# Score products of three softmax attentions as row tiles of 32 partitions, read straight from the key and query tiles

## The chip, the cores and the metric

One Trainium2 chip, all 8 NeuronCores, one launch. The input is 8 sequences of 512 tokens of width 128; each core takes one sequence, runs the same program and shares no data with the others. The time is device microseconds of the slowest core. Engines are named as in the profile: PE is TensorE's matmuls, PEld its weight loads, DVE VectorE, ACT ScalarE, POOL GpSimd, SP SyncE.

## What is computed

A chain of four attention blocks and four feed-forward blocks; each adds its input back and ends in a layer norm. The change touches three of the attentions, the ones with a softmax over 512 keys and 16 heads of 8 numbers each (the fourth, L1, is linear attention and isn't touched). Cut to what matters:

```python
# L0 (stage A0): causal, with a decay that grows with distance
scores = einsum('bhid,bhjd->bhij', Q, K) / sqrt(hd)
scores = where(causal_mask, -inf, scores) + decay
out    = einsum('bhij,bhjd->bhid', softmax(scores), V);  return out @ Wo.T + bo
# L2 (stage A2): queries from x, keys and values from inputs of their own, relu on q, k, v
score  = einsum('bhsd,bhtd->bhst', qh, kh) / sqrt(DH);   a = softmax(score) @ vh + queries
# L3 (stage A3): q and v with a low-rank update folded into the weights, then proj
attn   = softmax(einsum('bhnd,bhmd->bhnm', q, k) * ATTN_SCALE);  out = attn @ v
```

## The kernel before, in words

**Stages.** `program` runs nine stages one after the other: A0, M0, L1, F1, T1, A2, M2, A3, F3. A0, A2 and A3 are all built by `attention_stage` (L455). Stages meet at their ends: each needs the layer norm of the one before. So a stage's time adds to the whole.

**Operands of a head.** A head has 8 numbers, but occupies a block of 32 partitions: the 8 numbers in high and low parts, a row for the maximum, rows for the decay. Four heads make a group (`GH = 4`, `NG = 4` groups), and a group's keys `Kop[g]` and queries `Qop[g]` are tiles of 128 partitions x 512 tokens, head `hh` in partitions `32 hh` to `32 hh + 31` (`block(hh)`). To get the product of one head from a matmul over all 128 partitions, the kernel keeps for every group a second tile, `Kone[g]`, 128 x (4 heads x 512 tokens), in which the slice of head `hh` holds the head's 32 partitions of keys and zeros in the other 96. The zeros are set once (group 0 by DVE at L319, the others by POOL at L605). In every stage the keys are copied in: group 0 of A0 and A3 by ACT (L549, two heads) and DVE (L841, two heads), group 0 of A2 by DVE (L835, four casts), groups 1 to 3 by POOL (L624).

**The two kinds of score products.** For the softmax's maximum each head's scores are made with queries on the partitions: `rows(n)` (L691), one matmul of 128 queries x up to 512 keys into one of three PSUM banks `psR`, from which DVE takes the negated maximum (`maximum`, L866). There are 64 of these products per stage: n = (unit k, head hh), unit = (group g, 128 tokens u). When all 16 products of a group are done, PE turns the maxima (`turn_max`, L705), DVE adds them into `Qop[g]` (`take_max`, L872), and the scores are made again with keys on the partitions, now with the maximum subtracted: `columns(n)` (L720), 64 products into three banks `psC`. ACT takes the exponential (L588), and `weigh(k, half)` (L737) multiplies by the values: 4 heads x 2 passes, each a matmul on 32 columns of the array (`tile_position=(0, 32 hh)`). `turn_out` (L750), `copy_out` (ACT, L575) and `scale_out` (DVE, L878, L882) finish a group.

**The causal stage A0.** Each score product there is shorter (128 to 512 long, by u), and each is followed by a second matmul that adds the mask to its diagonal block: identity (bf16) times mask, 128 partitions, 128 long (L694 behind `rows`, L723 behind `columns`).

**What sets the order.** Every engine's program is written out by hand. On PE: the projections (L649, in A0 also the 2-partition matmul of the ramp, L653), `lower` (L664) and the first row products are interleaved; then row products run ahead up to number `LEAD`; then the main loop issues, for each n, `rows(n + LEAD)`, `columns(n)` and, every second head, a `weigh` of the unit before:

```python
    LEAD = NT * GH + GH            # L462: 20
...
                for n in range(HEADS):
                    if n + LEAD < HEADS:
                        rows(n + LEAD)
...
                    columns(n)
                    if hh % 2 and k:
                        weigh(k - 1, hh // 2)
```

When the row products are used up, the last `LEAD` column products run alone. `rows(n)` waits until DVE has taken maximum n - 3, `columns(n)` until ACT has taken exponential n - 3.

I call three parts of a stage the lead-in (up to the first column product), the main loop (to the last row product) and the tail.

Of the kernel before, what the change touches and what calls it, by code (L numbers as in the profile page):

```python
# [10 lines left out]
F32 = mybir.dt.float32  # L11
F32R = mybir.dt.float32r
# [270 lines left out]
class Globals:  # L283
# [3 lines left out]
    def __init__(self, nc, ctx):  # L287
# [9 lines left out]

        self.Kone = [m.sb(f"Kone{g}", [P, GH, T], F32R) for g in range(NG)]
        self.ramp, self.ramp_rows = m.sb("ramp", [2, 2, T], BF16), m.sb("ramp_rows", [2, 2, P], BF16)
# [15 lines left out]
    def clear(self, dve):  # L315

        dve.memset(self.rstd[:], 1.0)
        dve.memset(self.mv[:], 0.0).then_inc(self.made, 1)
        dve.memset(self.Kone[0][:].bitcast(F32), 0.0).then_inc(self.made, 1)  # L319

        dve.wait_ge(self.x_in, 16)
        dve.wait_ge(self.made, 2)

# [131 lines left out]
def attention_stage(nc, G, tag, wts, a=None, later=None, opening=False):  # L455
# [5 lines left out]

    LEAD = NT * GH + GH  # L462
    with ExitStack() as ctx:
# [4 lines left out]
        Qop, Kop = ([m.sb(f"{n}op{g}", [P, T], F32R) for g in range(NG)] for n in "QK")  # L468
        Kone = G.Kone
        if later:  # L470
# [7 lines left out]
        if not crossed:  # L478
# [8 lines left out]
            (m.sem(n) for n in ("projected", "whole_ready", "high_ready", "lowered", "op_ready"))  # L487
        keys_by_vector, keys_by_pool = m.sem("keys_by_vector"), m.sem("keys_by_pool")
        rows_made, maxed, max_turned, max_in = (m.sem(n) for n in ("rows_made", "maxed", "max_turned", "max_in"))
# [14 lines left out]
        def block(hh):  # L504
            return slice(BLOCK * hh, BLOCK * (hh + 1))

        with nc.Block() as program:
# [11 lines left out]
            def _(act):  # L519
# [21 lines left out]
                def take_operand(n):  # L541
                    g, s = tiles[n]
                    _, bias, ops, _ = sides[s]

                    act.wait_ge(lowered, n + 1)
                    if n == 0:

                        for hh in range(GH // 2):
                            last = act.activation(Kone[0][block(hh), hh, :], bank(0)[block(hh), :], ACT.Identity,  # L549
                                                  bias=bias[block(hh), g:g + 1])  # L550
                    else:
                        last = act.activation(ops[g][:], bank(n)[:], ACT.Identity, bias=bias[:, g:g + 1])  # L552
                    last.then_inc(op_ready, 1)

# [41 lines left out]
            def _(pool):  # L596
# [5 lines left out]
                pool.memset(VA[:, :, :, HD + 1:BLOCK], 0.0).then_inc(filled, 1)  # L602
                if opening:
                    for tile in Kone[1:]:
                        pool.memset(tile[:].bitcast(F32), 0.0).then_inc(filled, 1)  # L605

                    pool.wait_ge(filled, NG)

# [9 lines left out]

                pool.wait_ge(x_kept, 1)
                for g in range(1, NG):  # L620

                    pool.wait_ge(op_ready, 2 * g + 1)
                    for hh in range(GH):
                        pool.tensor_copy(Kone[g][block(hh), hh, :], Kop[g][block(hh), :]).then_inc(keys_by_pool, 1)  # L624

                        pool.wait_ge(keys_by_pool, GH * (g - 1) + hh + 1)
                if later:
# [4 lines left out]
            def _(pe):  # L632
# [24 lines left out]
                def lower(n):  # L657

                    if opening and n == 0:

                        pe.wait_ge(G.loaded, G.all_loaded)
                        pe.wait_ge(G.made, 5)
                    pe.wait_ge(high_ready, n + 1)
# [9 lines left out]
                def rows(n):  # L673
# [3 lines left out]
                    if u == 0 and hh == 0:  # L677

                        pe.wait_ge(op_ready, 2 * (g + 1))
                        if g:  # L680
                            pe.wait_ge(keys_by_pool, GH * g)
                        else:
                            pe.wait_ge(keys_by_vector, 1)
                    if n == 0:

                        pe.wait_ge(v_ready, 1)
                    elif n >= BANKS:

                        pe.wait_ge(maxed, n - BANKS + 1)
                    out = psR[n % BANKS]  # L690
                    mm = pe.matmul(out[:, 0:N], Qop[g][:, tokens(u)], Kone[g][:, hh, 0:N],  # L691
                                   start=True, stop=not causal, skip_group_check=True)
# [15 lines left out]
                def columns(n):  # L708
# [7 lines left out]
                    if n >= BANKS:  # L716

                        pe.wait_ge(exped, n - BANKS + 1)
                    out = psC[n % BANKS]
                    mm = pe.matmul(out[:, 0:N], Kone[g][:, hh, tokens(u)], Qop[g][:, lo:T],  # L720
                                   start=True, stop=not causal, skip_group_check=True)
# [86 lines left out]
            def _(dve):  # L808
# [22 lines left out]
                if crossed:  # L831
                    take_operand(0)
                    dve.wait_ge(op_ready, 1)
                    for hh in range(GH):
                        last = dve.tensor_copy(Kone[0][block(hh), hh, :], Kop[0][block(hh), :])  # L835
                    last.then_inc(keys_by_vector, 1)
                    take_operand(1)
                else:
                    dve.wait_ge(lowered, 1)
                    for hh in range(GH // 2, GH):  # L840
                        last = dve.tensor_scalar(Kone[0][block(hh), hh, :], psC[0][block(hh), :],  # L841
                                                 wts.kbias[block(hh), 0:1], None, ALU.add)
                    last.then_inc(keys_by_vector, 1)

# [1364 lines left out]
```

## Time and profile before

| | us |
|---|---|
| median of 3 runs | 643.34 |
| lowest, highest | 642.68, 646.6 |
| span of the profiled execution (slowest core, core 0) | 641.3 |
| spans of the eight cores in it | 635.7 to 641.3 |
| PE busy in it | 531.4 (83%) |
| DVE busy in it | 309.2 (48%) |
| ACT busy in it | 230.9 (36%) |

The profiled execution is an execution of its own; its time is its span of 641.3 us and whatever a run's time counts before the first and behind the last instruction, so the 2.0 us between it and the median is that and the spread between runs. The page's share of busy time says little here, since a matmul's recorded end overlaps the next one's start: the start-to-start distances in the timeline say how long PE really takes.

### The profile page before, as it was taken

The numbers are of one execution on the slowest core, as the hardware profiler recorded it, in microseconds if no ns is written. First come the engines' busy times: TensorE is split into PE (matmuls) and PEld (weight loads), VectorE is DVE, ScalarE is ACT, GpSimd is POOL, SyncE is SP. The second block draws the span as 40 slices with busy tenths as digits, with TensorE's granted clock in tenths as the row PEclk, the third lists the DMA queues.
The fourth block names the chain that finished last, engine by engine and source line by source line (L and its number), as shares of the span: only waits on it lengthen the run. The fifth ranks groups of instructions, "written<-read, shape, count | busy, mean of one in ns | idle before, by whom it ended". The sixth has DMA issues, their size and how long they took to land. (4 is left out here: it accounts for less than half of the span.)

```text
span 641.3 us, 10070 instructions; the slowest of 8 cores (635.7 to 641.3 us)
## 1 busy us (share of the span) xinstructions
PE 531.4 (83%) x2972; PEld 396.0 (62%) x2972; DVE 309.2 (48%) x739; ACT 230.9 (36%) x436; POOL 112.5 (18%) x129
## 2 busy tenths in 40 slices
PE   2999975999999956999986565799985995999972
PEld 1456644999999955899975444355534994445431
DVE  4366504334334345677316362887704323788514
ACT  1445541222222213655312030636661220656740
POOL 5270004313254021000001102450001003400002
PEclk9999985899999986999996777969995997999985
DMA  6000004121243002000004100400000000000000
GB/s 181 4 3 2 1 2 117 31 70 43 74 107 99 2 3 52 1 1 3 2 0 110 44 0 14 121 0 2 2 0 1 1 1 0 2 1 2 2 1 17
DMA packets 21989, 17.85 MB, mean 28 GB/s; under 512 B 5521, under 2 KB 18208, under 8 KB 21938
## 3 DMA queue, kind: packets, MB, share of 16 engines
q1 hardware_dynamic: 21074, 16.43, 9.6%
q10 hardware_dynamic: 864, 0.79, 0.5%
q8 instruction: 27, 0.44, 0.3%
q14 instruction: 24, 0.20, 0.1%
HBM read 16.94 MB, written 0.26 MB: 27 GB/s over the span
## 5 line engine op out<-in xcount | busy, mean ns | idle before, releaser
L866 DVE TENSOR_REDUCE A_negmax<-A_psR 128x1 fp32r<-128x512 f32 (+3 forms) x192 | 110.7, 618 | 32.6 <-PE A_psR L694 18.1
L588 ACT ACTIVATE A_PT<-A_psC 128x512 f32<-128x512 f32 (+3 forms) x192 | 96.8, 543 | 71.4 <-PE A_psC L720 45.2
L691 PE MATMUL A_psR<-g_Kone,A_Qop 128*128 128x512 f32 (+3 forms) x192 | 82.2, 448 | 7.4 <-DVE A_negmax L866 4.3
L720 PE MATMUL A_psC<-A_Qop,g_Kone 128*128 128x512 f32 (+3 forms) x192 | 74.0, 409 | 0.4 <-DVE A_Qop L872 0.3
L1191 PEld LDWEIGHTS M_psY<-gated_weights_M_W,M_act 128*128 128x128 f32 x288 | 69.7, 325 | 1.3
L1191 PE MATMUL M_psY<-gated_weights_M_W,M_act 128*128 128x128 f32 x288 | 68.4, 382 | 0.0
L691 PEld LDWEIGHTS A_psR<-g_Kone,A_Qop 128*128 128x128 f32 x192 | 37.5, 198 | 40.2 <-issue 37.5
L1343 DVE SCALAR_TENSOR_TENSOR M_act<-M_psa,gated_weights_M_b,M_gate 128x512 f32<-128x512 f32 x36 | 27.0, 750 | 72.5 <-ACT M_gate L1139 72.5
L737 PE MATMUL A_psO<-A_PT,A_VA 128*32 128x256 f32 (+3 forms) x768 | 55.6, 364 | 2.7 <-ACT A_Osb L575 1.5
L1139 ACT ACTIVATE M_gate<-M_psg,gated_weights_M_b 128x512 f32<-128x512 f32 x36 | 24.7, 687 | 90.5 <-PE M_psg L160 89.5
L720 PEld LDWEIGHTS A_psC<-A_Qop,g_Kone 128*128 128x128 f32 x192 | 35.8, 195 | 11.0 <-issue 8.8
L1309 DVE SCALAR_TENSOR_TENSOR g_X<-M_psY,M_w,g_X 128x128 f32<-128x128 f32 x80 | 22.4, 343 | 29.2 <-PE M_psY L1191 29.2
L280 POOL TENSOR_TENSOR g_rstd<-A_spread,g_minus_half 128x4 f32<-128x4 f32 x3 | 3.1, 1018 | 177.2 <-DVE A_spread L275 177.2
L737 PEld LDWEIGHTS A_psO<-A_PT,A_VA 128*32 128x32 f32 x768 | 15.6, 108 | 28.0 <-issue 25.8
L1191 PEld LDWEIGHTS M_psY<-experts_weights_M_W,M_act 128*128 128x128 f32 x128 | 30.7, 325 | 0.5
L1191 PE MATMUL M_psY<-experts_weights_M_W,M_act 128*128 128x128 f32 x128 | 30.3, 385 | 0.0
L624 POOL CAST g_Kone<-A_Kop 32x512 fp32r<-32x512 f32 x36 | 22.8, 632 | 41.4 <-ACT A_Kop L552 27.3
L994 POOL TENSOR_TENSOR gated_weights_M_W_low<-gated_weights_M_raw,gated_weights_M_W_high 128x768 fp32r<-128x768 f32 x12 | 21.9, 1826 | 1.7
L878 DVE RECIPROCAL A_rden<-A_psT 128x16 f32<-128x16 f32 x12 | 3.0, 252 | 39.7 <-PE A_psT L750 39.7
L991 POOL CAST gated_weights_M_W_high<-gated_weights_M_raw 128x768 fp32r<-128x768 f32 x12 | 9.9, 827 | 55.7 <-DMA gated_weights_M_raw<-L_ffn_We 55.7
L639 PE MATMUL A_psT<-g_ident,A_xs 128*128 128x128 f32 x12 | 3.4, 409 | 19.1 <-DVE A_xs L813 19.1
L1683 DVE SCALAR_TENSOR_TENSOR L_Q<-L_ex,L_re 64x512 f32<-64x512 f32 x16 | 11.0, 686 | 15.4 <-ACT L_re L1615 15.2
(414 smaller groups left out, 954.8 us busy)
## 6 DMA issues: line engine op xcount, KB each, us to landing
gated_weights_M_raw<-L_ffn_We SPq DMA_DIRECT2D x12, 384.0 KB, 3.6
gated_weights_M_W<-L_ffn_We SPq DMA_DIRECT2D x12, 192.0 KB, 4.2
A_raw_weights<-L_ffn_w SPq DMA_DIRECT2D x2, 512.0 KB, 7.8
experts_weights_M_W<-L_ffn_w SPq DMA_DIRECT2D x8, 128.0 KB, 5.2
M_raw_weights<-L_attn_Wq SPq DMA_DIRECT2D x1, 512.0 KB, 6.1
M_raw_weights<-L_attn_Wk SPq DMA_DIRECT2D x1, 512.0 KB, 7.1
M_raw_weights<-L_attn_Wv SPq DMA_DIRECT2D x1, 512.0 KB, 3.6
eed_forward_weights_L_Wo<-L_attn_Wo SPq DMA_DIRECT2D x1, 512.0 KB, 4.6
```

What stands on the lines that cost most here:

```text
L588: act.activation(PT[k % 2][:, hh, 0:N], psC[n % BANKS][:, 0:N], ACT.Exp).then_inc(exped, 1)
L624: pool.tensor_copy(Kone[g][block(hh), hh, :], Kop[g][block(hh), :]).then_inc(keys_by_pool, 1)
L691: mm = pe.matmul(out[:, 0:N], Qop[g][:, tokens(u)], Kone[g][:, hh, 0:N], start=True, stop=not causal, skip_group_check=True)
L720: mm = pe.matmul(out[:, 0:N], Kone[g][:, hh, tokens(u)], Qop[g][:, lo:T], start=True, stop=not causal, skip_group_check=True)
L737: mm = pe.matmul(psO[block(hh), lo + half * N:lo + (half + 1) * N], VA[:, u, GH * g + hh, :], PT[k % 2][:, hh, half * N:(half + 1) * N], s ...
L866: dve.tensor_reduce(negmax[g % 2][:, u, BLOCK * hh:BLOCK * hh + 1], psR[n % BANKS][:, 0:N], AX.X, ALU.max, negate=True).then_inc(maxed, 1)
L994: pool.tensor_tensor(low, raw, high.bitcast(F32), ALU.subtract).then_inc(self.cut_low, 1)
L1139: act.activation(gate[n % 2][:], psg[n % 2][:], ACT.Gelu, bias=bias)\
L1191: mm = pe.matmul(psY[x % 2][:, t, :], act_[n % RING][:, t:T:NT], weights.second(x)[:, c, :], start=(c == 0 and t == 0), stop=(c == C_ - 1 ...
L1309: last = dve.scalar_tensor_tensor(out=acc[:, t, :], in0=psY[x % 2][:, t, :], scalar=w[:, t, e:e + 1], in1=acc[:, t, :], op0=ALU.mult, op1= ...
L1343: dve.scalar_tensor_tensor(out=act_[n % RING][:], in0=psa[n % 2][:], scalar=bias, in1=gate[n % 2][:], op0=ALU.add, op1=ALU.mult)\
L1683: dve.scalar_tensor_tensor(out=Q[RING[r]][h][rows, :], in0=ex[0][rows, :], scalar=1.0, in1=re[0][rows, :], op0=ALU.min, op1=ALU.add)\
```

## The change

`Kone` goes away, with its memsets and copies and the waits for them. Both kinds of score product now read the head's 32 partitions of `Kop[g]` and `Qop[g]` directly, so that each is a matmul over 32 partitions x 128 columns of the array, at row position 32 hh. `LEAD` is 22 in place of 20, so that the row product and the column product that stand side by side belong to heads two blocks apart.

```diff
-    LEAD = NT * GH + GH
+    LEAD = NT * GH + GH + GH // 2
...
-        self.Kone = [m.sb(f"Kone{g}", [P, GH, T], F32R) for g in range(NG)]
...
-        dve.memset(self.Kone[0][:].bitcast(F32), 0.0).then_inc(self.made, 1)
...
-                    if n == 0:
-
-                        for hh in range(GH // 2):
-                            last = act.activation(Kone[0][block(hh), hh, :], bank(0)[block(hh), :], ACT.Identity,
-                                                  bias=bias[block(hh), g:g + 1])
-                    else:
-                        last = act.activation(ops[g][:], bank(n)[:], ACT.Identity, bias=bias[:, g:g + 1])
-                    last.then_inc(op_ready, 1)
+                    act.activation(ops[g][:], bank(n)[:], ACT.Identity, bias=bias[:, g:g + 1]).then_inc(op_ready, 1)
...
-                    for tile in Kone[1:]:
-                        pool.memset(tile[:].bitcast(F32), 0.0).then_inc(filled, 1)
...
-                    pool.wait_ge(op_ready, 2 * g + 1)
-                    for hh in range(GH):
-                        pool.tensor_copy(Kone[g][block(hh), hh, :], Kop[g][block(hh), :]).then_inc(keys_by_pool, 1)
...
-                        if g:
-                            pe.wait_ge(keys_by_pool, GH * g)
-                        else:
-                            pe.wait_ge(keys_by_vector, 1)
...
-                    mm = pe.matmul(out[:, 0:N], Qop[g][:, tokens(u)], Kone[g][:, hh, 0:N],
+                    mm = pe.matmul(out[:, 0:N], Qop[g][block(hh), tokens(u)], Kop[g][block(hh), 0:N],
...
-                    mm = pe.matmul(out[:, 0:N], Kone[g][:, hh, tokens(u)], Qop[g][:, lo:T],
+                    mm = pe.matmul(out[:, 0:N], Kop[g][block(hh), tokens(u)], Qop[g][block(hh), lo:T],
...
                 if crossed:
                     take_operand(0)
-                    dve.wait_ge(op_ready, 1)
-                    for hh in range(GH):
-                        last = dve.tensor_copy(Kone[0][block(hh), hh, :], Kop[0][block(hh), :])
-                    last.then_inc(keys_by_vector, 1)
                     take_operand(1)
-                else:
-                    dve.wait_ge(lowered, 1)
-                    for hh in range(GH // 2, GH):
-                        last = dve.tensor_scalar(Kone[0][block(hh), hh, :], psC[0][block(hh), :],
-                                                 wts.kbias[block(hh), 0:1], None, ALU.add)
-                    last.then_inc(keys_by_vector, 1)
```

Where the instructions stand. PE in A0, the first column products of the main loop, before (psR are the banks of row products, psC of column products, g_masks the mask matmuls):

```order
L720 MATMUL A0_psC0<-A0_Qop0,g_Kone0 128x512
L723 MATMUL A0_psC0<-g_masks,g_identb 128x128
L691 MATMUL A0_psR0<-g_Kone1,A0_Qop1 128x256
L694 MATMUL A0_psR0<-g_masks,g_identb 128x128
L720 MATMUL A0_psC1<-A0_Qop0,g_Kone0 128x512
L723 MATMUL A0_psC1<-g_masks,g_identb 128x128
L691 MATMUL A0_psR1<-g_Kone1,A0_Qop1 128x256
L694 MATMUL A0_psR1<-g_masks,g_identb 128x128
```

and in the changed kernel, whose lines are L663 for `rows`, L692 for `columns`, L666 and L695 for the masks:

```order
L692 MATMUL A0_psC0<-A0_Qop0,A0_Kop0 128x512
L695 MATMUL A0_psC0<-g_masks,g_identb 128x128
L663 MATMUL A0_psR2<-A0_Kop1,A0_Qop1 128x256
L666 MATMUL A0_psR2<-g_masks,g_identb 128x128
L692 MATMUL A0_psC1<-A0_Qop0,A0_Kop0 128x512
L695 MATMUL A0_psC1<-g_masks,g_identb 128x128
L663 MATMUL A0_psR0<-A0_Kop1,A0_Qop1 128x384
L666 MATMUL A0_psR0<-g_masks,g_identb 128x128
```

The order is the same but for the row products, which are two numbers further; what is new is that every product is on 32 partitions and every mask between two of them still on 128.

PE in A2, two heads of the main loop, before (psO takes the weighed values):

```order
L737 MATMUL A2_psO<-A2_PT0,A2_VA 32x256 x4
L691 MATMUL A2_psR1<-g_Kone1,A2_Qop1 128x512
L720 MATMUL A2_psC2<-A2_Qop0,g_Kone0 128x512
L691 MATMUL A2_psR2<-g_Kone1,A2_Qop1 128x512
L720 MATMUL A2_psC0<-A2_Qop0,g_Kone0 128x512
L737 MATMUL A2_psO<-A2_PT1,A2_VA 32x256 x4
```

and now (L709 is `weigh`):

```order
L709 MATMUL A2_psO<-A2_PT0,A2_VA 32x256 x4
L663 MATMUL A2_psR0<-A2_Kop1,A2_Qop1 128x512
L692 MATMUL A2_psC2<-A2_Qop0,A2_Kop0 128x512
L663 MATMUL A2_psR1<-A2_Kop1,A2_Qop1 128x512
L692 MATMUL A2_psC0<-A2_Qop0,A2_Kop0 128x512
L709 MATMUL A2_psO<-A2_PT1,A2_VA 32x256 x4
```

The four products between two weighings stand in the same order, in four different blocks of 32 partitions and four different banks.

DVE in A2, ahead of its first maximum, before (A_VA are the values, A_Kop and A_Qop the operands of group 0, then of group 1):

```order
L826 SCALAR_TENSOR_TENSOR A_Kop<-A_high,iddle_weights_cross_low_mask,A_whole 128x512
L835 COPY g_Kone<-A_Kop 32x512 x4
L826 SCALAR_TENSOR_TENSOR A_Qop<-A_high,iddle_weights_cross_low_mask,A_whole 128x512
L849 TENSOR_TENSOR A_VA<-A_psR,middle_weights_cross_bv 128x64x8
L855 TENSOR_SCALAR A_VA<-A_VA 128x64x8
```

and now:

```order
L798 SCALAR_TENSOR_TENSOR A_Kop<-A_high,iddle_weights_cross_low_mask,A_whole 128x512
L798 SCALAR_TENSOR_TENSOR A_Qop<-A_high,iddle_weights_cross_low_mask,A_whole 128x512
L811 TENSOR_TENSOR A_VA<-A_psR,middle_weights_cross_bv 128x64x8
L817 TENSOR_SCALAR A_VA<-A_VA 128x64x8
L798 SCALAR_TENSOR_TENSOR A_Kop<-A_high,iddle_weights_cross_low_mask,A_whole 128x512
```

The four casts are gone and everything behind them moves up.

## Rows read from the trace of the kernel before

**Rows 1.** The page's first line.
```profile
span 641.3 us, 10070 instructions; the slowest of 8 cores (635.7 to 641.3 us)
```

**Rows 2.** Busy time by stretch: A0's lead-in, main loop and tail; A2's; A3's.
```profile
core 0: us, PE busy (x) PEld busy (x) DVE busy (x) ACT busy (x) POOL busy (x), PEclk, DMA share, GB/s
25.10:39.70 14.60, 13.12 (x65) 6.93 (x63) 8.45 (x21) 6.93 (x11) 8.09 (x15) 1.00 0.01 2
39.70:76.00 36.30, 36.30 (x340) 23.28 (x340) 22.34 (x48) 19.70 (x44) 6.66 (x6) 1.00 0.01 2
76.00:90.50 14.50, 13.21 (x158) 8.14 (x157) 2.62 (x6) 8.30 (x24) 0.00 (x0) 1.00 0.01 2
...
424.30:461.40 37.10, 37.10 (x255) 20.01 (x253) 29.16 (x49) 24.05 (x44) 2.00 (x1) 0.97 0.01 1
461.40:478.00 16.60, 15.53 (x135) 6.27 (x133) 2.63 (x6) 12.33 (x23) 0.00 (x0) 1.00 0.00 1
550.30:564.60 14.30, 11.88 (x38) 6.70 (x39) 12.37 (x20) 6.63 (x11) 7.31 (x12) 1.00 0.00 1
564.60:601.20 36.60, 36.60 (x254) 18.80 (x254) 29.24 (x50) 24.25 (x44) 0.00 (x0) 1.00 0.00 1
```

**Rows 3.** Timeline of PE, two heads of A2's main loop: start, length, instruction.
```profile
440.98 0.50 PE L691 MATMUL A_psR<-g_Kone,A_Qop 128*128 128x512 f32 x1
441.32 0.40 PE L720 MATMUL A_psC<-A_Qop,g_Kone 128*128 128x512 f32 x1
441.55 0.39 PE L691 MATMUL A_psR<-g_Kone,A_Qop 128*128 128x512 f32 x1
441.78 0.40 PE L720 MATMUL A_psC<-A_Qop,g_Kone 128*128 128x512 f32 x1
442.11 0.64 PE L737 MATMUL A_psO<-A_PT,A_VA 128*32 128x256 f32 x8
442.68 0.50 PE L691 MATMUL A_psR<-g_Kone,A_Qop 128*128 128x512 f32 x1
```

**Rows 4.** Groups by shape: the weighing matmuls, mean ns of one behind the comma.
```profile
L737 PE MATMUL A_psO<-A_PT,A_VA 128*32 128x256 f32 x576 | 45.6, 390 | 2.5 <-ACT A_Osb L575 1.5 <-ACT A_PT L588 1.0
```

**Rows 5.** Timeline of DVE in A3: five maxima without a wait between them.
```profile
559.53 3.07 DVE L866 TENSOR_REDUCE A_negmax<-A_psR 128x1 fp32r<-128x512 f32 x5
```

**Rows 6.** Timeline of PE and ACT in A3's tail.
```profile
604.64 1.09 ACT L588 ACTIVATE A_PT<-A_psC 128x512 f32<-128x512 f32 x2 [0.57 <-PE A_psC L720]
...
605.95 0.64 PE L737 MATMUL A_psO<-A_PT,A_VA 128*32 128x256 f32 x8
...
607.18 0.64 PE L737 MATMUL A_psO<-A_PT,A_VA 128*32 128x256 f32 x8
```

**Rows 7.** Timeline of PE in A0's main loop.
```profile
40.25 0.23 PE L694 MATMUL A_psR<-g_masks,g_identb 128*128 128x128 bf16 x1
40.29 0.47 PE L720 MATMUL A_psC<-A_Qop,g_Kone 128*128 128x512 f32 x1
40.60 0.23 PE L723 MATMUL A_psC<-g_masks,g_identb 128*128 128x128 bf16 x1
...
43.01 0.23 PE L723 MATMUL A_psC<-g_masks,g_identb 128*128 128x128 bf16 x1
43.17 0.64 PE L737 MATMUL A_psO<-A_PT,A_VA 128*32 128x256 f32 x8
```

**Rows 8.** Timeline of PE and PEld in A0's lead-in: a matmul over 2 partitions.
```profile
24.47 0.39 PE L653 MATMUL A_psO<-g_ramp,g_ramp_rows 2*128 2x512 bf16 x1
24.79 0.19 PEld L664 LDWEIGHTS A_psC<-A_high,g_low_rows 128*128 128x128 f32 x1 [0.23 <-issue]
24.89 0.19 PEld L691 LDWEIGHTS A_psR<-g_Kone,A_Qop 128*128 128x128 f32 x1
```

**Rows 9.** Timeline of DVE in A2, and busy time around A2's first column product.
```profile
403.30 1.71 DVE L835 CAST g_Kone<-A_Kop 32x512 fp32r<-32x512 f32 x4
...
416.70:424.30 7.60, 6.36 (x14) 3.58 (x15) 6.86 (x12) 0.00 (x0) 6.71 (x9) 0.50 0.00 0
...
558.00:564.60 6.60, 4.47 (x15) 2.25 (x15) 6.31 (x11) 0.69 (x1) 2.44 (x4) 1.00 0.00 0
```

More of the change, by code:

```diff
@@ L318, in clear @@
         dve.memset(self.mv[:], 0.0).then_inc(self.made, 1)
-        dve.memset(self.Kone[0][:].bitcast(F32), 0.0).then_inc(self.made, 1)
         dve.wait_ge(self.x_in, 16)
-        dve.wait_ge(self.made, 2)
+        dve.wait_ge(self.made, 1)
     def make(self, dve):
@@ L468, in attention_stage @@
         Qop, Kop = ([m.sb(f"{n}op{g}", [P, T], F32R) for g in range(NG)] for n in "QK")
-        Kone = G.Kone
         if later:
@@ L487, in attention_stage @@
             (m.sem(n) for n in ("projected", "whole_ready", "high_ready", "lowered", "op_ready"))
-        keys_by_vector, keys_by_pool = m.sem("keys_by_vector"), m.sem("keys_by_pool")
         rows_made, maxed, max_turned, max_in = (m.sem(n) for n in ("rows_made", "maxed", "max_turned", "max_in"))
@@ L602, in _ @@
                 pool.memset(VA[:, :, :, HD + 1:BLOCK], 0.0).then_inc(filled, 1)
-                if opening:
-                    for tile in Kone[1:]:
-                        pool.memset(tile[:].bitcast(F32), 0.0).then_inc(filled, 1)
-                    pool.wait_ge(filled, NG)
                 pool.wait_ge(xs_ready, NT)
@@ L617, in _ @@
                         .then_inc(x_kept, 1)
-                pool.wait_ge(x_kept, 1)
-                for g in range(1, NG):
-                    pool.wait_ge(op_ready, 2 * g + 1)
-                    for hh in range(GH):
-                        pool.tensor_copy(Kone[g][block(hh), hh, :], Kop[g][block(hh), :]).then_inc(keys_by_pool, 1)
-                        pool.wait_ge(keys_by_pool, GH * (g - 1) + hh + 1)
                 if later:
@@ L661, in lower @@
                         pe.wait_ge(G.loaded, G.all_loaded)
-                        pe.wait_ge(G.made, 5)
+                        pe.wait_ge(G.made, 4)
                     pe.wait_ge(high_ready, n + 1)
```

## The prediction

> **What bounds the kernel now.** First the spans and the total: the profiled execution spans 641.3 us on its slowest core [rows 1], 2.0 us under the median of 643.34; I sum changes against the span and add them to the median. Then the windows by stretch, to see which engine is full in each part of the three stages that change [rows 2]; A0's three parts sum to 65.4 us. In all three main loops PE is: 36.30 of 36.30 us, 37.10 of 37.10, 36.60 of 36.60, while DVE, which follows the row products, is busy for 29.16 and 29.24 us in A2 and A3. The lead-ins aren't PE's: in A3's PE works 11.88 of 14.30 us and DVE 12.37. The tails have no DVE work; PE fills 15.53 of 16.60.
>
> Then the timeline, for what a pair of heads costs PE [rows 3]. From one row product behind a weighing to the next it is 442.68 - 440.98 = 1.70 us. A product follows a product after 0.23 us (a stream of 512 columns is about 0.21 of it), for its weights are loaded during the one before. The first product behind a weighing costs 0.34, so 0.11 more: its load stands open. The step from the last product to the weighing costs 0.33, so 0.10 more than a stream: PE runs empty before the array is used in another shape. The weighing holds PE 0.57 us.
>
> DVE takes five maxima in 3.07 us [rows 5]; with one lasting 0.68 that is (3.07 - 0.68) / 4 = 0.60 us each, 1.20 for two heads. So it has 0.50 us of slack in each 1.70.
>
> **A2 and A3: products side by side.** Nothing is taken from PE's list; each product is as long as before, but covers 32 of 128 partitions, and the four between two weighings lie in four blocks and four banks. The question is whether they run side by side. No row of before shows that for blocks of partitions. The nearest is the weighing, four blocks of columns: eight matmuls with a mean of 0.390 us each [rows 4], 3.1 us in sum, stand within 0.64 us [rows 3]. I take it that blocks of partitions do the same. Ends: all four at once, 0.34 + 0.10 = 0.44 in place of 0.34 + 0.23 + 0.23 + 0.33 = 1.13, a pair of heads at 1.01 us; only two at once, 0.34 + 0.33 = 0.67, a pair at 1.24; none, 1.70 as now.
>
> The Trainium skill ("TensorE: Matmul & The Clock Gate", Part 3) says that matmuls in different row groups run together and gives 3.07x for four row tiles of 512 columns. By that figure the four would take an estimated 1.13 / 3.07 = 0.37 us; since DVE then sets the pace, the sum below would be the same. No run here shows it yet.
>
> With either overlap PE would need at most 36.6 - 21 x 0.46 = 26.9 us for the main loop of A3. DVE needs more: its 29.24 us less two maxima that now lie in the lead-in, 28.0, and it will still wait where PE turns maxima and outputs; I put 1.5 us for that, of the 7.4 us that it waits now. So 29.5 us: A3 -7.1, A2 37.1 - 29.5 = -7.6. This is the ceiling too: however fast PE gets, no more than 7.4 and 7.9 us of waiting can go.
>
> LEAD 22: the lead-in, at DVE's pace there, grows by two maxima, +1.2 us per stage. The tail runs 22 heads. A pair there costs 1.23 us now (607.18 - 605.95), PE's; ACT takes two exponentials in 1.09 with 0.57 of waiting before them [rows 6]. With the second product beside the first, PE needs 1.00, so ACT and PE are about level; I take 1.05. Tail: 16.6 - 10 x 1.23 + 11 x 1.05 = 15.85, -0.75 per stage.
>
> Copies of keys: in A2 DVE's four casts (1.71 us, [rows 9]) stand ahead of the query operand, the values and the first row product; their going is worth at most 1.7, and I take 1.4, since the values' own products are late next. In A3 two 32-partition instructions on DVE and one of two on ACT go; the values are late next there too, -0.3 (0 to -0.7). The zero fills of A0 and POOL's copies (groups 1 to 3, done ahead of the lead-in's row products) are hidden behind the load of x and the projections; POOL's other work starts earlier, and nothing in these stages waits for it.
> A2: -7.6 + 1.2 - 0.75 - 1.4 = -8.55. A3: -7.1 + 1.2 - 0.75 - 0.3 = -6.95. Together -15.5.
>
> **A0: products between masks.** Here each product is followed by a mask matmul over all 128 partitions, and this speaks against the change. Now, from mask to next product is 0.04 us, and from a 512-long product to its mask 0.31, that is a stream of 0.21 and 0.10 empty [rows 7]. Once products are on 32 partitions and masks on 128, every step from mask to product changes the array's shape. What that costs can be read at two places. From mask to weighing, also a change of shape, it is 0.16 us (43.01 to 43.17). And the lead-in has a matmul over 2 partitions among full ones [rows 8]: the next load comes 0.32 us behind it, its 512 columns and 0.11 empty, though in [rows 3] loads overlap; and that load stands open for 0.10 (24.79 to 24.89). So mask to product becomes 0.16 + 0.11 = 0.27 in place of 0.04: +0.23. The step from product to mask has its 0.10 already and stays. Ends: 0 if such a switch is free, 0.23 + 0.10 if both directions pay.
> The stage has 128 products; 30 of them stand behind a weighing, where the switch is paid already. 98 x 0.23 = +22.5 us. PE is full in the main loop, and idle for 14.60 - 13.12 and 14.50 - 13.21, 2.8 us, in lead-in and tail; 2.5 of that may hide a part. A0: +20.0. No overlap helps here, for between any two products lies a full mask.
>
> The Trainium skill ("TensorEngine Tiling (Array Packing)", Key Properties) says that changing the tiling mode drains TensorE. The rows agree with 0.10 to 0.11 us and add an open load of 0.11. By the drain alone A0 would pay 98 x 0.12 = 11.8 us, and the whole would come out at about 637 to 640; since the load is in the rows, I count it.
>
> **Sum.** +20.0 - 15.5 = +4.5: span 645.8, median 643.34 + 4.5 = 647.8 us. Within 1% of before (636.9 to 649.8), which is about what a measurement of this kernel can tell from no change. Own range 641 to 655: an overlap of the weaker kind with more waits by DVE adds 4 to 6, a fuller hiding in A0 takes 4.
>
> **Rivals.**
> *Blocks of partitions do not overlap.* Place: the main loops of A2 and A3. Two products on different blocks still take 0.23 us each; PE stays at 1.70 a pair, the longer lead-in and shorter main loop cancel, only the casts go (-1.7, less some switches around the turns). 643.34 + 20.0 + 0 = 663 us. It decides from the point where a pair of heads stays over 1.45 us. For it: no row shows such overlap. Against it: the column blocks of [rows 4]. 18%.
> *The switch in A0 is nearly free.* If the next product's weights load during the mask as now, only some 0.05 per product is left, +5: 643.34 + 5 - 15.5 = 633 us. For it: mask to product is so short now. Against it: [rows 8], where after 2 partitions nothing is loaded ahead. 15%.
> *The clock falls.* In A2, when PE had only row products at DVE's pace, the granted clock was 0.50, that is 1.2 in place of 2.4 GHz (416.7 to 424.3 us); the like stretch of A3 kept 1.00 [rows 9]. In A0 PE would now spend more of its time empty. Its streams are 128 products of on average 320 columns, 17 us, masks 7 and weighings 9 (0.47 x 320/512 x 32): 33 us at 2.4 GHz, twice that at 1.2. Half the stage at 1.2 GHz: +16.5, 664 us. 10%.
> *The change does not act as told* (the products still run as full ones): A0, A2 and A3 stay, the casts go, LEAD is neutral: 642 us. 7%.
> My forecast has 50%.
>
> **Chances.** Faster: 15% from the cheap switch and 2% from the lower edge of the forecast, 0.17. Same: 34% of the forecast's 50 and the 7 of the idle change, 0.41. Slower: 14% of the forecast's upper part, 18 and 10, 0.42. Range: 630 (the cheap switch with a full tail gain) to 666 (no overlap, or a clock lost for half a stage).
>
> **What would show it.** Mask to product in A0 at about 0.27 us and A0's main loop near 50 us; in A2 and A3 starts of products less than 0.1 us apart, DVE almost without waits and main loops near 29.5 us; the A2 casts' 1.4 us at its first row product. Wrong would be: a mask-to-product step under 0.1, products in A2 still 0.23 apart, or a granted clock of 0.50 inside a main loop.

## The result and the profile after

The changed kernel takes 728.18 us (median of 4 runs, 723.61 to 737.62) beside 644.64 (642.68 to 646.6, 4 runs) for the kernel before: a ratio of 1.1265, 95% interval 1.1207 to 1.1323. The forecast was 647.8 with a range from 630 to 666. It is missed by 80 us, and the result lies outside the range. Where one die of a run shows a lower granted clock than the other and takes longer (the 737.62 us here, three of six runs with tiles in A2 and A3 below), the ratio leaves the run out, while medians and ranges keep it.

First the page's first line and its row of the granted clock, one digit for each fortieth of the span:

```profile
span 721.8 us, 9952 instructions; the slowest of 8 cores (709.9 to 721.8 us)
...
PEclk9965555555999999869999686765698698855695
```

The span is 80.5 us longer than in [rows 1]. Seven slices in a row stand at 5: from 41.7 us on, for 136.5 us, the clock's records show 0.50, that is 1.2 GHz in place of 2.4. Now the busy time by stretch, as in [rows 2]: lead-in, main loop and tail of A0, of A2, of A3 (core 3, the slowest):

```profile
core 3: us, PE busy (x) PEld busy (x) DVE busy (x) ACT busy (x) POOL busy (x), PEclk, DMA share, GB/s
25.00:45.50 20.50, 19.93 (x69) 9.56 (x68) 10.24 (x23) 6.85 (x11) 0.00 (x0) 0.91 0.00 1
45.50:127.00 81.50, 81.50 (x323) 38.03 (x322) 22.41 (x47) 19.36 (x42) 0.00 (x0) 0.50 0.00 1
127.00:156.30 29.30, 29.18 (x169) 13.78 (x168) 2.32 (x5) 10.15 (x25) 0.00 (x0) 0.50 0.00 1
470.80:495.20 24.40, 18.74 (x36) 7.20 (x36) 22.22 (x29) 6.58 (x10) 6.66 (x4) 0.59 0.11 29
495.20:531.70 36.50, 35.59 (x244) 14.43 (x244) 27.12 (x45) 23.00 (x42) 0.00 (x0) 0.67 0.00 1
531.70:549.40 17.70, 15.97 (x147) 6.58 (x146) 3.58 (x8) 13.23 (x26) 0.00 (x0) 1.00 0.01 2
621.90:638.50 16.60, 14.46 (x41) 6.43 (x41) 13.51 (x22) 7.03 (x11) 0.00 (x0) 0.81 0.01 1
638.50:680.00 41.50, 41.15 (x245) 15.59 (x244) 27.50 (x45) 23.09 (x42) 0.00 (x0) 0.50 0.00 1
680.00:698.00 18.00, 16.25 (x147) 6.69 (x146) 3.59 (x8) 13.18 (x25) 0.00 (x0) 1.00 0.00 1
```

| us, lead-in / main / tail | before (core 0) | after (core 3) | change |
|---|---|---|---|
| A0 | 14.6 / 36.3 / 14.5 = 65.4 | 20.5 / 81.5 / 29.3 = 131.3 | +65.9 |
| A2 | 17.8 / 37.1 / 16.6 = 71.5 | 24.4 / 36.5 / 17.7 = 78.6 | +7.1 |
| A3 | 14.3 / 36.6 / 16.6 = 67.5 | 16.6 / 41.5 / 18.0 = 76.1 | +8.6 |

The changes of the three stages sum to 81.6 us, against 80.5 for the span; the two profiled cores aren't the same one, and the rest of the program is 1.1 us shorter. The third number from the end of a row, the granted clock, is to be read first: the same main loops that had 1.00, 0.97 and 1.00 in [rows 2] now have 0.50, 0.67 and 0.50. The other cores of this execution show the same in A0 (131 to 132 us), and differ in A2 (75 to 79) and A3 (68 to 76) by how long their clock is at 0.50: a main loop of A3 takes 31.8 us on the cores where 7.1 us of it are at 0.50, 36.6 with 24.5 and 41.5 where all of it is.

What the change was to do is in the trace all the same. PE in A0's lead-in, while the clock still was 1.00, to be held against [rows 7], with the weight load of the product (PEld):

```profile
38.35 0.23 PE L666 MATMUL A_psR<-g_masks,g_identb 128*128 128x128 bf16 x1
38.51 0.18 PEld L663 LDWEIGHTS A_psR<-A_Kop,A_Qop 32*128 32x128 f32 x1
38.52 0.50 PE L663 MATMUL A_psR<-A_Kop,A_Qop 32*128 32x512 f32 x1
38.95 0.23 PE L666 MATMUL A_psR<-g_masks,g_identb 128*128 128x128 bf16 x1
...
60.55 0.79 PE L663 MATMUL A_psR<-A_Kop,A_Qop 32*128 32x512 f32 x1
61.27 0.29 PE L666 MATMUL A_psR<-g_masks,g_identb 128*128 128x128 bf16 x1
61.49 0.58 PE L692 MATMUL A_psC<-A_Qop,A_Kop 32*128 32x256 f32 x1
```

From mask to mask with a 512-long product between them it takes 38.95 - 38.35 = 0.60 us. Before, it was 0.04 + 0.31 = 0.35, and the prediction had 0.27 + 0.31 = 0.58. Of the 0.25 more, 0.13 lie ahead of the product and 0.12 behind its start, where its weight load stands open: the load begins at 38.51, with the product and not during the mask before it. The last three rows are the main loop at 0.50: the same product with its mask costs 0.72 + 0.22 = 0.94 us, so the clock alone adds 0.34 to each.

PE in A2's main loop, two heads, at 0.50, to be held against [rows 3]:

```profile
501.56 0.79 PE L663 MATMUL A_psR<-A_Kop,A_Qop 32*128 32x512 f32 x1
501.56 0.79 PE L692 MATMUL A_psC<-A_Qop,A_Kop 32*128 32x512 f32 x1
501.56 0.79 PE L663 MATMUL A_psR<-A_Kop,A_Qop 32*128 32x512 f32 x1
501.68 0.76 PE L692 MATMUL A_psC<-A_Qop,A_Kop 32*128 32x512 f32 x1
502.37 1.08 PE L709 MATMUL A_psO<-A_PT,A_VA 128*32 128x256 f32 x8
503.38 0.79 PE L663 MATMUL A_psR<-A_Kop,A_Qop 32*128 32x512 f32 x1
```

The four products start within 0.12 us: blocks of partitions do run side by side. But at 1.2 GHz the pair of heads takes 503.38 - 501.56 = 1.82 us, more than the 1.70 that it took at 2.4 GHz one after the other. The halved clock takes back more than the overlap gives.

The Trainium skill ("TensorE: Matmul & The Clock Gate", Part 3) says that matmuls in different row groups run together, with starts some 4 ns apart. By that the trace agrees on three of the four here; the fourth comes 0.12 us later. In the last kernel below all four start within 0.01 us.

### The profile page after: what moved, and what is told of

Same layout as the page of the kernel before. It is cut to its first block and busy times, and to the rows that moved or that the text cites. A ratio compares the mean times of both kernels' runs of the same rounds, so it can differ in the third digit from the quotient of the medians.

```text
span 721.8 us, 9952 instructions; the slowest of 8 cores (709.9 to 721.8 us)
## 1 busy us (share of the span) xinstructions
PE 608.7 (84%) x2972; PEld 409.7 (57%) x2972; DVE 307.2 (43%) x730; ACT 230.8 (32%) x434; POOL 84.9 (12%) x90
## 5 line engine op out<-in xcount | busy, mean ns | idle before, releaser
L663 PE MATMUL A_psR<-A_Kop,A_Qop 32*128 32x512 f32 (+3 forms) x192 | 93.4, 657 | 7.6 <-DVE A_negmax L828 6.5
L692 PE MATMUL A_psC<-A_Qop,A_Kop 32*128 32x512 f32 (+3 forms) x192 | 91.0, 635 | 0.0
L709 PE MATMUL A_psO<-A_PT,A_VA 128*32 128x256 f32 (+3 forms) x768 | 77.0, 489 | 3.4 <-ACT A_Osb L564 1.9
L663 PEld LDWEIGHTS A_psR<-A_Kop,A_Qop 32*128 32x128 f32 x192 | 38.6, 254 | 65.1 <-issue 60.7
L692 PEld LDWEIGHTS A_psC<-A_Qop,A_Kop 32*128 32x128 f32 x192 | 39.1, 250 | 20.2 <-issue 12.2
L709 PEld LDWEIGHTS A_psO<-A_PT,A_VA 128*32 128x32 f32 x768 | 18.5, 128 | 29.0 <-issue 25.2
L695 PE MATMUL A_psC<-g_masks,g_identb 128*128 128x128 bf16 x64 | 18.4, 287 | 0.0
L1505 PE MATMUL L_psN<-L_VA,L_AT 128*128 128x65 f32 x128 | 17.1, 267 | 0.6 <-ACT L_S L1592 0.6
```

What stands on the lines that cost most here:

```text
L663: mm = pe.matmul(out[:, 0:N], Qop[g][block(hh), tokens(u)], Kop[g][block(hh), 0:N], start=True, stop=not causal, skip_group_check=True)
L692: mm = pe.matmul(out[:, 0:N], Kop[g][block(hh), tokens(u)], Qop[g][block(hh), lo:T], start=True, stop=not causal, skip_group_check=True)
L695: mm = pe.matmul(out[:, 0:P], G.identb[:], G.masks[:, 1, :], start=False, stop=True, skip_group_check=True)
L709: mm = pe.matmul(psO[block(hh), lo + half * N:lo + (half + 1) * N], VA[:, u, GH * g + hh, :], PT[k % 2][:, hh, half * N:(half + 1) * N], s ...
L1505: mm = pe.matmul(out, AT[r % 2][h][:, c, :], VA[:, c, 2 * r + h, :], start=(i == 0 and h == 0), stop=(c == 0), skip_group_check=True)
```

## The experiments

My theory after the result: the time is lost to the granted clock, which falls wherever the score products are read from 32 partitions and don't overlap closely, or where the array's shape switches at every product. The rivals: that it is one property alone (the 32 partitions, or the empty time at switches), that it begins in the lead-in and is only inherited by the main loop, or that LEAD 22 has a part in it. All kernels are compared with the kernel before on the same chip.

**Which stages.** The change in A2 and A3 alone, then in A0 alone; a stage that isn't changed keeps its padded keys and LEAD 20. In the second kernel `tiled` names A0 in place of the two.

```diff
+    tiled = tag in ('A2', 'A3')
-    LEAD = NT * GH + GH
+    LEAD = NT * GH + GH + (GH // 2 if tiled else 0)
+                def row_pair(g, hh, u, N):
+                    if tiled:
+                        return Qop[g][block(hh), tokens(u)], Kop[g][block(hh), 0:N]
+                    return Qop[g][:, tokens(u)], Kone[g][:, hh, 0:N]
```

> A0 as before (padded keys, its lead 20), A2 and A3 as changed. Theory 1 (nearly all of the loss is a granted clock of 0.50 that comes with the mix of 32-partition products and 128-partition masks in A0): A0 is back at about 65 us from first row product to last weighing, A2 and A3 keep their 78.6 and 76.1 of the changed kernel, total about 644 + 7 + 9 = 660. Rival (the stages disturb one another, or something outside the attentions moved): the total stays over 680. If A2 and A3 keep the full clock here, about 630.

> The counterpart: only A0 as changed, A2 and A3 as before. Theory 1: A0 takes about 131 us, the total is about 644 + 66 = 710, with the granted clock at 0.50 from about 40 us on for more than 100 us. Rival as above: less than 690.

Measured: A2 and A3 alone 657.32 us (654.92 to 666.17), ratio 1.0222 (1.0166 to 1.0278); A0 alone 709.35 (708.25 to 710.44), ratio 1.1012 (1.0969 to 1.1054). 0.0222 + 0.1012 is 0.1234 of the 0.1265, so the parts add up, and A0 has four fifths. In the second, A0 takes 131 to 132 us on all cores, and A2 and A3 take what they took before: the stages don't disturb one another. On core 0 of the first A0 takes 65 us as before, and the main loop of its A3 shows the tiles with the clock mostly at 1.00:

```profile
564.60:596.20 31.60, 30.40 (x244) 13.70 (x242) 26.67 (x45) 22.83 (x42) 0.00 (x0) 0.89 0.00 1
```

and PE's timeline inside that main loop, and then DVE's:

```profile
577.17 0.49 PE L703 MATMUL A_psR<-A_Kop,A_Qop 32*128 32x512 f32 x1
577.17 0.50 PE L732 MATMUL A_psC<-A_Qop,A_Kop 32*128 32x512 f32 x1
577.27 0.46 PE L703 MATMUL A_psR<-A_Kop,A_Qop 32*128 32x512 f32 x1
577.40 0.47 PE L732 MATMUL A_psC<-A_Qop,A_Kop 32*128 32x512 f32 x1
577.79 0.64 PE L749 MATMUL A_psO<-A_PT,A_VA 128*32 128x256 f32 x8
578.36 0.50 PE L703 MATMUL A_psR<-A_Kop,A_Qop 32*128 32x512 f32 x1
```

```profile
575.25 3.81 DVE L879 TENSOR_REDUCE A_negmax<-A_psR 128x1 fp32r<-128x512 f32 x6
```

A pair takes 578.36 - 577.17 = 1.19 us, between the prediction's two ends of 1.01 and 1.24, for its four products start over 0.23 us. DVE takes six maxima here without a wait, in 3.81 us: (3.81 - 0.69) / 5 = 0.62 each, where [rows 5] have 0.60. The main loop of 31.6 holds 7.1 us at 0.50; with 0.28 us lost for each of those (36.6 - 31.8 over 24.5 - 7.1, from the cores of the changed kernel) it would be about 29.6 at 1.00, an estimate, where 29.5 was predicted. So the step on the overlap stands, and the clock is what fails.

**Is it the 32 partitions or the switches?** Two kernels, each with one of the two. In the first, A0's products stay on 128 partitions as before, and each mask is cut into four matmuls on blocks of 32 columns, so that the shape switches as often as in the changed kernel. The second is the first kernel of above, but in A2 and A3 all products read block 0, to take the overlap away; heads 1 to 3 of each group get the scores of head 0.

```diff
-                        mm = pe.matmul(out[:, tokens(u)], G.identb[:], G.masks[:, 0, :], start=False, stop=True,
-                                       skip_group_check=True)
+                        for j in range(GH):
+                            mm = pe.matmul(out[block(j), tokens(u)], G.identb[:, block(j)], G.masks[:, 0, :], start=False,
+                                           stop=True, tile_position=(0, BLOCK * j), skip_group_check=True)
```

```diff
-                        return Qop[g][block(hh), tokens(u)], Kop[g][block(hh), 0:N]
+                        return Qop[g][block(0), tokens(u)], Kop[g][block(0), 0:N]
```

> The kernel before, padded keys on 128 partitions, but each mask matmul of A0 is cut into four matmuls on 32 columns of the array each, so that the array's shape changes between each product and its mask just as often as in the changed kernel, while every matmul still reads 128 partitions. Theory 1a (the clock falls because of the empty time at the changes of shape): A0 falls to 0.50 here as well and takes over 110 us, total over 690. Theory 1b (it falls because the products use 32 partitions): the clock stays 1.00 in A0, only the switches are paid, A0 about 85 us, total about 664.

> As e1_tiles_A2_A3, but in A2 and A3 all products, rows and columns, read block 0 of their group, so that no two stand in different blocks (heads 1 to 3 of each group get head 0's scores: this part of the computation is changed). If different blocks are what lets products overlap, they start 0.21 to 0.23 us apart again (0.43 at half clock). Whether the clock falls: theory 1a says that A2's and A3's main loops keep 1.00, since PE streams for as long as before; theory 1b says that they run at 0.50 for good, pair of heads about 2.9 us, total over 700.

Measured: split masks 701.94 us (698.27 to 705.61), ratio 1.0897 (1.0821 to 1.0972); one block 733.45 us (one run). A0's three parts with split masks, core 5:

```profile
23.40:41.70 18.30, 17.45 (x128) 8.43 (x126) 9.31 (x21) 6.88 (x11) 8.78 (x16) 1.00 0.00 1
41.70:122.80 81.10, 81.10 (x597) 39.55 (x593) 23.41 (x49) 20.11 (x44) 5.89 (x5) 0.52 0.00 1
122.80:139.40 16.60, 15.55 (x226) 8.55 (x222) 2.37 (x5) 9.18 (x24) 0.00 (x0) 1.00 0.01 2
```

Not one product is on 32 partitions here, and the main loop takes 81.1 us at 0.52, where the changed kernel has 81.5 at 0.50. The clock falls as the loop begins, after a lead-in at 1.00. So products on 32 partitions aren't needed to lose it; full products with masks in 32-column pieces between them are enough. The pieces are also smaller than the mask was, and no run tells the switching from that. The tail has the clock back on this core, and with it the stage shows what the switches cost without the clock: 16.6 us in place of 14.5, and 18.3 in place of 14.6 in the lead-in. On others it has it late or not at all (up to 25.1 us).

One block, A3's main loop, and PE in A2's main loop:

```profile
615.90:678.80 62.90, 62.90 (x243) 30.48 (x242) 29.34 (x47) 25.08 (x42) 0.00 (x0) 0.50 0.00 1
```

```profile
440.50 0.79 PE L703 MATMUL A_psR<-A_Kop,A_Qop 32*128 32x512 f32 x1
441.10 0.62 PE L732 MATMUL A_psC<-A_Qop,A_Kop 32*128 32x512 f32 x1
441.52 0.62 PE L703 MATMUL A_psR<-A_Kop,A_Qop 32*128 32x512 f32 x1
441.95 0.62 PE L732 MATMUL A_psC<-A_Qop,A_Kop 32*128 32x512 f32 x1
442.50 1.08 PE L749 MATMUL A_psO<-A_PT,A_VA 128*32 128x256 f32 x8
```

This is the order of [rows 3] with the same sizes of streams, PE is busy for 62.90 of 62.90 us, product follows product after 0.42 us, which is one stream of 512 at 1.2 GHz, and still the clock stays at 0.50 for the whole loop. With 128 partitions the same list was at 0.97 and 1.00 [rows 2]. These loops begin at 0.50 on all eight cores, so what they show is that this list doesn't get the clock back. Before, A2's main loop began at 0.50 too [rows 9] and still had 0.97 over its length. So 32 partitions without overlap are enough as well, with no time empty beyond that of before. Either property keeps the clock low without the other, and the rival that only one of them does it falls; that one thing lies behind both isn't excluded. The rows also show that products in one block don't overlap.

The Trainium skill ("TensorE: Matmul & The Clock Gate", "Why this matters for your kernels") advises to leave no idle gaps between bursts of matmuls, since these throttle TensorE again. The 62.90 us at 0.50 above have no such gap by the profile: keeping PE busy was not enough here.

**Does the main loop only inherit the clock from the lead-in?** In the first kernel the lead-in's row products are padded ones on 128 partitions; in the second they are issued twice besides, so that PE is full ahead of the main loop; the third does the latter in A0.

```diff
+                def row_pair(n, g, hh, u, N):
+                    if tiled and n >= LEAD:
+                        return Qop[g][block(hh), tokens(u)], (Kop[g][block(hh), 0:N] if g else Kone[0][block(hh), hh, 0:N])
+                    return Qop[g][:, tokens(u)], Kone[g][:, hh, 0:N]
...
+                    for _ in range(1 if tiled and 4 <= n < LEAD else 0):
+                        pe.matmul(out[:, 0:N], *row_pair(n, g, hh, u, N), start=True, stop=True, skip_group_check=True)
```

> As e1_tiles_A2_A3, but in A2 and A3 the row products of the lead-in (n below 22) read the padded keys of groups 0 and 1 as in the kernel before, on 128 partitions; from the main loop on the products are on 32. Theory 2a (the clock falls in the lead-in, where 32-partition row products stand alone at DVE's pace, and the main loop holds whichever clock it starts with for long): A3, whose lead-in held 1.00 before, keeps 1.00 and its main loop takes about 30 us; A2, whose lead-in fell before too, stays near 0.50 for long; total about 644. Theory 2b (the main loop's mix itself can't hold 1.00): no better than e1, about 657.

> As f1_padded_lead_in, with each padded row product of the lead-in from n = 4 on issued twice (the first result is overwritten), to fill PE's waits for DVE there. Theory 2a: A2 too enters its main loop at 1.00, both main loops take about 30 us, total about 630, faster than before. Theory 2b: about 657.

> A0 alone with tiles from its main loop on, its lead-in padded and doubled as in f2; A2 and A3 as before. Separates the predicted cost of the switches from that of the clock. If A0's main loop can hold 1.00 once it starts there, A0 takes 65 + 15 to 20 = 80 to 85 us, total about 662. If its mix of short products, masks and switches can't, the clock falls to 0.50 in the main loop all the same and the total is over 690.

Measured: padded lead-in 657.04 us (649.19 to 664.09), ratio 1.0169 (1.0105 to 1.0233); doubled 663.32 (660.27 to 677.39), 1.0292 (1.0254 to 1.033); A0 with a doubled lead-in 710.43 (709.87 to 710.99), 1.104 (1.1 to 1.1079). A0 of the last, lead-in and main loop:

```profile
26.40:43.70 17.30, 16.34 (x87) 9.63 (x85) 9.44 (x23) 6.87 (x11) 9.85 (x12) 1.00 0.00 1
43.70:124.00 80.30, 80.30 (x324) 37.62 (x323) 22.58 (x48) 19.30 (x42) 0.00 (x0) 0.51 0.00 1
```

The lead-in has 1.00 on this core and four others, and of the main loop's 80.3 us 78.2 are at 0.50. In A3 with a padded lead-in all cores have their lead-in at 0.97 to 1.00, and their main loops take 31.8 to 42.0 us with 6.8 to 42.0 of it at 0.50, in one execution of one program. With the doubled lead-in it is at 1.00 on all eight cores, and main loops of 35.3 to 41.3 us follow with 17.1 to 37.5 of it at 0.50; A3 on core 2, lead-in and main loop:

```profile
559.70:576.20 16.50, 15.92 (x59) 9.64 (x59) 13.39 (x22) 7.00 (x11) 2.42 (x4) 1.00 0.00 0
576.20:616.90 40.70, 40.07 (x241) 15.22 (x240) 27.50 (x45) 23.07 (x42) 0.00 (x0) 0.56 0.00 1
```

So the main loops lose the clock also when they begin with it, in A0 for nearly the whole loop, in A2 and A3 for a part that differs by core. The doubled kernel is no faster than the padded one, though 630 us was expected if the lead-in were the cause. The ratio of the padded one (1.0169) can't be told from that of tiles throughout A2 and A3 (1.0222), as their intervals overlap.

**LEAD.** LEAD back to 20 with the tiles in A2 and A3, so that the row product and the column product that stand side by side lie in the same block; and LEAD 22 with no tile at all.

```diff
-    LEAD = NT * GH + GH + (GH // 2 if tiled else 0)
+    LEAD = NT * GH + GH + (0 if tiled else 0)
```

> As e1_tiles_A2_A3 with LEAD 20, so that the row and the column product side by side are of the same block of 32 partitions. If products in one block can't overlap, four products take three streams in place of about one: at 1.00 a pair of heads about 1.5 us, at 0.50 about 2.6. Total between 650 (if PE's fuller time brings the clock back sooner) and 685. If blocks don't matter, 657 as e1.

> LEAD 22 in A2 and A3 and nothing else: no product on 32 partitions. Lead-in +1.2 us, main loop one pair shorter (-1.7), tail one pair longer (+1.23): +0.7 us per stage, 644 to 645 us beside 643, with the granted clock as before. A time of 650 us or more would put a part of the loss on LEAD and take it from the 32 partitions.

Measured: tiles with LEAD 20 688.91 us (687.37 to 690.45), ratio 1.0705 (1.066 to 1.075); LEAD 22 alone 646.75 (646.33 to 649.54), 1.0054 (1.0034 to 1.0073). With LEAD 20 each main loop takes 49.2 us, all of it at 0.50, on every core; the four products of a pair take 1.15 us to the weighing, against 0.81 in four blocks and 2.00 in one, and the time is 4 us above the range expected. So with less overlap (62.9 and 49.2 us) the whole loop stays at 0.50; only with four blocks side by side do some cores get 1.00 for a part of it (31.2 to 42.0 us over all the kernels with full tiles). LEAD 22 alone costs 3.5 us, more than the 1 to 2 expected. In A3, core 0, lead-in, main loop and tail:

```profile
552.00:568.20 16.20, 14.42 (x41) 8.24 (x41) 13.79 (x23) 7.02 (x11) 7.30 (x12) 0.85 0.00 1
568.20:603.50 35.30, 35.29 (x242) 18.92 (x241) 27.23 (x45) 22.96 (x42) 0.00 (x0) 0.97 0.00 1
603.50:621.30 17.80, 16.75 (x145) 6.72 (x144) 3.44 (x8) 13.43 (x25) 0.00 (x0) 1.00 0.01 2
```

The longer lead-in (16.2 against 14.3) is the part not foreseen: 4.9 us of it have 0.50, where the kernel before had 1.00 throughout. Where the same lead-in keeps 1.00, as in the kernel with padded lead-in, it takes 15.4 us. The tail is one pair longer, 17.8 against 16.6; it is the same 17.7 with tiles, so the tiles give the tail next to nothing. PE waits there for ACT's copy out of a unit, as in A3's tail with tiles in A2 and A3, core 0:

```profile
605.06 0.64 PE L749 MATMUL A_psO<-A_PT,A_VA 128*32 128x256 f32 x8 [0.62 <-ACT A_Osb L576]
```

**Some pairs on 32 partitions, the rest full.** If overlap pays and the clock is the price, full products between the tiles may hold it. A0 as before; in the main loops of A2 and A3 every second pair of heads reads its block of 32 partitions of the padded tiles (the diff), or every fourth (`% 4`), or every second from head 8 on (`i >= 8` besides); lead-in and tail are full, LEAD is 22.

```diff
+                def of(i, hh):
+                    small = some and 0 <= i < HEADS - LEAD and i // 2 % 2 == 0
+                    return block(hh) if small else slice(0, P)
...
+                    mm = pe.matmul(out[:, 0:N], Qop[g][of(n - LEAD, hh), tokens(u)], Kone[g][of(n - LEAD, hh), hh, 0:N],
...
+                    mm = pe.matmul(out[:, 0:N], Kone[g][of(n, hh), hh, tokens(u)], Qop[g][of(n, hh), lo:T],
```

> A0 as before. In the main loops of A2 and A3 every other pair of heads is read from 32 partitions, the pairs between them, the lead-in and the tail from 128 partitions as before; LEAD is 22 there. If the granted clock is lost only where products on 32 partitions follow one another without full ones between, it stays at 1.00 and the pairs cost 1.70 and 1.20 us in turn: main loops of about 32 us in place of 37, 4 to 5 us less per stage net of the longer lead-in, 634 to 638 us. If half of the products on 32 partitions are enough to lose the clock, main loops reach 38 to 55 us and the time is 650 to 680 us.

> As the kernel with every other pair on 32 partitions, but only every fourth. Clock held: five or six pairs of 22 at 1.20 in place of 1.70 us, 2.5 us less per main loop, LEAD 22 about neutral: 638 to 641 us. If even so few lose the clock: 645 us and over.

> As the kernel with every other pair on 32 partitions, but the first four pairs of each main loop are full too, so that the loop starts as before. If what loses the clock is the start of the loop, this one holds it where the other doesn't: 636 to 640 us. If it is the mix itself, the clock falls behind the eighth head and the time is 648 to 670 us.

Measured: every second 644.35 us (642.59 to 664.71), ratio 1.0016 (0.9999 to 1.0032); every fourth 643.34 (643.05 to 645.64), 1.0004 (0.9991 to 1.0016); every second from head 8 on 641.06 (640.39 to 641.67), 0.9948 (0.9929 to 0.9967). The first lies between the two cases expected (634 to 638, and 650 to 680), the second between 641 and 645. The last is 2.2 us below the kernel before, half a percent but clear of the noise, and 5.7 below the one with LEAD 22 alone. Its A3 main loop on core 6, and PE in it, a wait and then four products side by side:

```profile
565.10:598.00 32.90, 31.27 (x240) 15.24 (x238) 26.66 (x44) 22.98 (x42) 0.00 (x0) 0.97 0.01 1
```

```profile
581.25 0.64 PE L742 MATMUL A_psO<-A_PT,A_VA 128*32 128x256 f32 x8 [0.54 <-ACT A_Osb L576]
...
584.10 0.49 PE L696 MATMUL A_psR<-g_Kone,A_Qop 32*128 32x512 f32 x1
...
584.11 0.50 PE L725 MATMUL A_psC<-A_Qop,g_Kone 32*128 32x512 f32 x1
584.53 0.64 PE L742 MATMUL A_psO<-A_PT,A_VA 128*32 128x256 f32 x8
```

The main loops take 32.7 to 33.0 us on all eight cores, where LEAD 22 alone takes 35.0 to 35.5. They have 0.0 to 1.9 us at 0.50, each time the end of a stretch that began in the lead-in, so none of them loses the clock. Nine pairs of 21 are tiled, and they save about 2.4 us, 0.27 each and not the 0.51 between 1.70 and 1.19. Of the 2.2 us missing from 9 x 0.51 = 4.6, PE waits 1.1 for ACT's copy out (0.54 in the row shown) and 0.5 for DVE's maxima; the rest isn't traced. With tiles from the first head on, A3's main loops have 3.4 to 9.4 us at 0.50 and take 33.6 to 35.8. So both the mix and the start of the loop matter, and the expectation of 636 to 640 was too good by 1 us.

## Why the prediction was wrong

- **The full clock, assumed in every term.** This is the step that failed. All durations were taken from rows at 1.00 and applied to a PE that does less work in the same time or stands empty more often. The case was among the rivals as "The clock falls" with 10%, for half of A0 and none of A2 and A3. It was the outcome, in all three stages, and its price of +16.5 us was too low twice over: in A0 the low clock covers the whole main loop and tail and not half the stage, and it costs more there than the 33 us of streams that I counted. A0 gained 65.9 us; 98 switches at 0.25, less the 2.5 hidden, are 22, so about 44 are the clock's, an estimate, since no run has A0's tiled main loop at 1.00. At 0.50 the switches themselves are slower too, as 0.94 against 0.60 us for a product with its mask shows.
- **A0, switch +0.23 us per product.** Right in sum (0.25 measured), with its parts otherwise divided: mask to product 0.17 and not 0.27, product to mask 0.43 and not 0.31. That A0's main loop would be near 50 us isn't borne out or refuted at 1.00; at the 0.50 it had, it took 81.5.
- **"Blocks of partitions do not overlap", 18%.** Excluded: starts within 0.12 us, a pair at 1.19 us with the clock at 1.00. All four at once take 584.53 - 584.10 = 0.43 us to the weighing, where the prediction had 0.44. The main-loop term (29.5 us) is met at 1.00 by about 29.6 worked out from 31.6, but partly by luck: DVE is busy there for 26.67 us and not 28.0, which leaves 2.9 us of waits and not 1.5. In the changed kernel it isn't reached.
- **"The switch in A0 is nearly free", 15%,** and **"the change does not act as told", 7%.** Both excluded by the 0.60 us and the 32 partitions in the rows.
- **Lead-in +1.2 us per stage.** Right at 1.00 (15.4 against 14.3, +1.1, in A3), and missed for the clock: 16.6 us in the changed kernel, with 6.3 of it at 0.50.
- **Tail -0.75 us per stage.** Mis-sized and of the wrong sign: 17.7 against 16.6, +1.1. I let a pair fall from 1.23 to 1.05; measured it is 17.8 with full products and 17.7 with tiles. I had only ACT's two exponentials in it, not its copy out of each unit, which stands in the same queue.
- **The casts of A2, -1.4.** Not seen: A2's lead-in grew from 17.8 to 24.4 us with 19.9 of it at 0.50 (7.6 before), so that its saving can't be told from the rest. No run isolates it.

What stays open is what in the split masks and in the 32 partitions makes the clock fall, why equal main loops of A2 and A3 get the clock on one core and not on another, and which part of the mixed order holds it. The kernel before isn't free of it either: on three of its eight cores A0's main loop has 3.4 us at 0.50 just behind its start and takes 37.9 in place of 36.3 us.

## What to carry to other kernels

Before matmuls are made smaller, or switched in shape, in a loop that PE fills at 2.4 GHz, price the whole loop at the lower of the two clocks beside the overlap: here a gain of 0.51 us on the 1.70 of a pair of heads turned into a loss of 0.12. Look at the granted clock by stretch first, on every core, since the loss may show on some only. If tiles are worth trying, mix them with full products and start behind the loop's first pairs, the one order here that gained, by 0.5%. A0, whose masks switch the array's shape at every product, lost 10% of the whole time by them and is better left full.

## What the runs showed of the hardware

- Products over 32 of 128 partitions, streamed one behind the other (0.42 us at 512 columns) with PE at 62.90 of 62.90 us, stayed at the 1.2 GHz that the loop began with to its end; the same list over 128 partitions, begun at 1.2 too in A2, got 2.4 back (0.97 over the loop).
- Full products alternating with masks cut into 32-column pieces lost the clock with no product on 32 partitions: 81.1 us for a loop of 36.3.
- A 512-long product on 32 partitions between two full masks costs 0.25 us more than a full one at 2.4 GHz (0.60 against 0.35 from mask to mask), about half ahead of it and half behind its start.
- Row products and column products in different blocks of 32 partitions and different banks overlap (four starts within 0.12 us, at best 0.01); in one block they don't (0.42 us apart at 1.2 GHz).
